# The causal mask of the maxima pass as one full-array matmul per head, in place of two on each half of TensorE's array

### What does this kernel compute?

```python
xn = layernorm(x)
x + attention(xn, w_attn, w_proj) + moe(xn, Wr, W1, b1, W2, b2)

# attention: 16 heads of 16 channels, causal, with a slope per head on the distance
att = q @ k.T / sqrt(16)
att = softmax(att + where(rel <= 0, slopes * rel, -inf))
y = (att @ v) @ w_proj.T

# moe: 8 experts, 2 per token, at most 80 tokens of a batch per expert; h = relu(buf @ W1 + b1), y = h @ W2 + b2
```

### Which lines change?

The mask of a query tile is added for each head of the pair by one matmul over all 128 rows of the array and 128 key columns, from a new tile mask_all that holds the mask and an identity. Before, it was two matmuls of 64 rows and 64 key columns for each head, from the half of the array on which the head's queries lie. The masks of the second pass (L1067) stay as they were. The number of mask matmuls of the maxima falls from 4096 to 2048, and one small constant is loaded at the start.

```diff
@@ attention_phase @@
         maskT = sb("maskT", [P, 2, 2, P], BF16)
+        mask_all = sb("mask_all", [P, 2, P], BF16)
...
-                                 (maskT[:].bitcast(U16), c_maskT), (blank_rows[:], c_blank)):
+                                 (maskT[:].bitcast(U16), c_maskT), (blank_rows[:], c_blank),
+                                 (mask_all[:].bitcast(U16), c_mask_all)):
                     sp.dma_start(dst, src).then_inc(s_w, 16)
...
-                        for half in range(2):
-                            for s in range(2):
-                                rows, key = slice(64 * s, 64 * s + 64), at + qt * P + half * (P // 2)
-                                last = pe.matmul(units[:, M_SLOT[r], s, key:key + P // 2], maskT[rows, 0, half],
-                                                 maskT[rows, 1, half, half * (P // 2):(half + 1) * (P // 2)],
-                                                 start=False, stop=(half == 1), skip_group_check=True)
+                        key = at + qt * P
+                        for s in range(2):
+                            last = pe.matmul(units[:, M_SLOT[r], s, key:key + P], mask_all[:, 0], mask_all[:, 1],
+                                             start=False, stop=True, skip_group_check=True)
                         at += n
                     last.then_inc(m_ready, 1)
...
+        "c_mask_all": bf16_bits(np.stack([mask_k, np.eye(P)], axis=1)),
         "c_maskT": bf16_bits(np.concatenate([halves, halves])),
```

More of the change, by code:

```diff
@@ L89, in next, with attention_phase @@
         return self.before + self.n
-def attention_phase(nc, top, x, waT, wpT, wr, w1, w2, c_krows, c_ident, c_ident32, c_maskT, c_blank, c_tri, c_erank, c_slot, c_token,
+def attention_phase(nc, top, x, waT, wpT, wr, w1, w2, c_krows, c_ident, c_ident32, c_maskT, c_mask_all, c_blank, c_tri, c_erank, c_slot, c_token,
                     b1T, xhl_dram, out, qk_dram, slots, logits, scales, tokens, b1s, routing, senders, blocks, weights):
@@ L191, in _ @@
                 sp.wait_ge(s_rows, 8 * 16)
-                sp.wait_ge(s_w, 7 * 16)
+                sp.wait_ge(s_w, 8 * 16)
             @block.vector
@@ L197, in _ @@
                 dve.memset(scales[:, M_1:M_2 + 1], 0.0)
-                dve.wait_ge(s_w, 7 * 16)
+                dve.wait_ge(s_w, 8 * 16)
                 for n, w in ((M_A, wa32), (M_P, wp32), (M_R, wr32)):
@@ L1681, in _, with program @@
                         down(n, 1, k)
-def program(nc, x, waT, wpT, wr, w1, b1T, w2, b2, c_krows, c_ident, c_ident32, c_maskT, c_blank, c_tri, c_erank, c_slot,
+def program(nc, x, waT, wpT, wr, w1, b1T, w2, b2, c_krows, c_ident, c_ident32, c_maskT, c_mask_all, c_blank, c_tri, c_erank, c_slot,
             c_token, out):
@@ L1706, in program @@
         weights = Weights(nc, top, w1, w2, ring)
-        attention_phase(nc, top, x, waT, wpT, wr, w1, w2, c_krows, c_ident, c_ident32, c_maskT, c_blank, c_tri, c_erank,
+        attention_phase(nc, top, x, waT, wpT, wr, w1, w2, c_krows, c_ident, c_ident32, c_maskT, c_mask_all, c_blank, c_tri, c_erank,
                         c_slot, c_token, b1T, xhl_dram, out, qk_dram, slots, logits, scales, tokens, b1s, routing,
```

### Where does the old version spend its time?

The page is one execution under the profiler, slowest core; times in us unless marked ns, Lnnn a source line. Parts: engine busy times, 40 slices in busy tenths (PEclk is TensorE's granted clock), DMA queues, the critical chain, the costliest instruction groups (busy, mean ns, idle before and its releaser), DMA issues. The chain is left out here.

```text
span 2434.0 us, 64946 instructions
## 1 busy us (share of the span) xinstructions
PE 2206.5 (91%) x24200; PEld 1430.5 (59%) x24200; DVE 1705.1 (70%) x3174; ACT 1569.8 (64%) x2346; POOL 1240.3 (51%) x1753
## 2 busy tenths in 40 slices
PE   2699999999999999998898898599999999999996
PEld 0355555555555555554454454387887888888885
DVE  3789989999999998998988987265634434333333
ACT  1466666667666666666666666487866666666663
POOL 2245444444444455456566653167747737763323
PEclk9899999999999999999999999699999999999998
DMA  2344453444444544544554452468746644643433
GB/s 78 109 156 139 134 167 128 150 156 138 162 140 135 166 135 136 163 148 158 178 160 160 153 170 90 138 166 183 163 79 131 116 76 102 136 80 53 71 51 35
DMA packets 379904, 315.83 MB, mean 130 GB/s; under 512 B 141595, under 2 KB 359825, under 8 KB 379690
## 3 DMA queue, kind: packets, MB, share of 16 engines
q1 hardware_dynamic: 344372, 269.71, 38.1%
q0 software_dynamic: 35328, 43.33, 9.3%
HBM read 141.37 MB, written 162.79 MB: 125 GB/s over the span
## 5 line engine op out<-in xcount | busy, mean ns | idle before, releaser
L892 ACT ACTIVATE probs<-units,scales 128x1024 f32<-128x1024 f32 (+1 forms) x768 | 737.2, 968 | 279.9 <-PE units L1060 243.4
L677 DVE TENSOR_REDUCE maxima<-units 128x2 f32<-128x768 f32 (+3 forms) x1024 | 811.6, 817 | 94.7 <-PE units L1043 94.3
L542 POOL TENSOR_SCALAR_AFFINE_SELECT probs<-probs 128x512 f32<-128x512 f32 x512 | 315.2, 637 | 537.2 <-ACT probs L892 535.7
L1581 DVE TENSOR_TENSOR hs<-relu,hs 128x640 f16<-128x640 f32 x256 | 211.9, 828 | 446.4 <-ACT hs L1551 446.4
L1551 ACT ACTIVATE relu<-ps_h,b1s,scales 128x320 f32<-128x320 f32 x512 | 315.7, 617 | 262.3 <-PE ps_h L1643 258.4
L1643 PE MATMUL ps_h<-xb,w1s 128*128 128x320 f16 x3072 | 464.3, 301 | 11.2 <-DVE w1s L1575 7.5
L1660 PE MATMUL ps_o<-w2s,hs 128*128 128x256 f16 x3840 | 461.8, 273 | 0.0
L1511 POOL DMA_INDIRECT out<-yo,meta x160 | 266.4, 1665 | 288.9 <-DVE yo L1598 248.1
L1660 PEld LDWEIGHTS ps_o<-w2s,hs 128*128 128x128 f16 x3840 | 376.5, 98 | 57.8
L1643 PEld LDWEIGHTS ps_h<-xb,w1s 128*128 128x128 f16 x3072 | 301.6, 98 | 119.7 <-issue 9.8
L1085 PE MATMUL ps_y<-probs,v_ones 128*32 128x512 f32 (+3 forms) x4096 | 332.2, 442 | 7.8 <-DVE y_nrm L700 6.9
(11 more groups left out here) (159 smaller groups left out, 2294.0 us busy)
## 6 DMA issues: line engine op xcount, KB each, us to landing
qk_scratch<-qk_rows SPq DMA_DIRECT2D x128, 256.0 KB, 2.3
q_st<-qk_scratch SPq DMA_DIRECT2D x256, 96.0 KB, 2.3
k_st<-qk_scratch SPq DMA_DIRECT2D x256, 96.0 KB, 2.4
slots<-blank SPq DMA_DIRECT2D x32, 680.0 KB, 3.6
xin<-x SPq DMA_DIRECT2D x32, 512.0 KB, 4.6
xhl_scratch<-xhl SPq DMA_DIRECT2D x32, 512.0 KB
qk_scratch<-qk_rows SPq DMA_DIRECT2D x128, 128.0 KB, 2.1
w_share<-w SPq DMA_DIRECT2D x64, 256.0 KB, 5.4
```

The source lines that it names most:

```text
L542: pool.affine_select(out=own, in_=own, pattern=[[0, HPG], [1, P]], compare_op=ALU.is_ge, fill=0.0, base=0, channel_multiplier=-1).then_inc ...
L677: last = dve.tensor_reduce(maxima[:, g % 2, :, at_q:at_q + 1].rearrange("p s o -> p (s o)"), units[:, M_SLOT[r], :, at:at + n], AX.X, ALU.max)
L892: act.activation(probs[:, g % 2, 2 * jj:2 * jj + 2, r * T:r * T + size], units[:, S_SLOT[r], :, 0:size], ACT.Exp, scale=sc(S_INV)).then_in ...
```

### How fast was the old version?

| | |
|---|---|
| time, median of 3 | 2440.08 us (2436.14 to 2441.31) |
| the profiled execution | 2435.73 us, its span 2434.0 us |
| TensorE (PE) busy | 2206.5 us, 91% of the span |
| TensorE weight loads (PEld) | 1430.5 us, 59% |
| VectorE (DVE) | 1705.1 us, 70% |
| ScalarE (ACT) | 1569.8 us, 64% |
| GpSimd (POOL) | 1240.3 us, 51% |
| mask matmuls of the maxima (L1043) | x4096, 202.4 us, 189 ns each |
| products of the maxima (L1037) | x2048, 286.2 us, 302 ns each |
| reductions of the maxima (L677, DVE) | x1024, 811.6 us, 817 ns each |

### What was expected?

The prediction took TensorE to come nearest to setting the attention stage's pace. Terms of 1.7, 1.5 and 0.7 us a batch made 3.9, 125 us in all; a third absorbed left about 83 us, so 2522 us, range 2475 to 2570.

### Did it help?

Run time went up by 2.0%.

The changed kernel takes 2488.78 us (median of 3, 2488.36 to 2490.28) against 2440.08 us: 48.7 us slower, with a ratio on record of 1.0205 (95% interval 1.0182 to 1.0228; the two medians alone divide to 1.0200). The loss is clear of noise; whether it is more or less than 2% the interval leaves open. The time lies in the attention stage: the first matmul of the expert stage starts at 1563.23 us in the trace before and at 1618.48 us in the trace after, 55.3 us later, and the whole span grows by 53.1 us.

The account below looks back on a forecast made before the run.

Parts of the forecast that it names:

- TensorE is the engine nearest to the pace of the attention stage: Attention stage: TensorE busy 373.1 of 400 us, VectorE 361.7; only about 3 us a batch of TensorE's time is idle.
- A tile's mask goes from 0.06 to 0.114 us: Each query tile's mask: two full matmuls one behind the other take 0.114 us in place of 0.06 us, +0.054 us.
- A passage costs 0.09 to 0.10 us: On TensorE, switching from half-array to full-array matmuls costs 0.10 us, and switching back 0.09 us.
- A mask ahead of a full-array piece only moves the passage: Where full-array work follows the mask, the switch from half-array matmuls only moves ahead of the mask; none is added.
- The sum is 3.9 us a batch: Attention stage: added mask time and new array switches make 3.9 us of TensorE time a batch, 125 us in all.
- 1.7 us of columns: Masks of the 32 query tiles of a batch: +0.054 us each for full matmuls in sequence, 1.7 us a batch.
- 1.5 us of two new passages at each of eight tiles: Where a point's second query tile follows the mask, 8 times a batch: two new array switches each, 1.5 us.
- The third term: Where probability sums on 32-column tiles follow the mask, 8 times a batch: one more switch each, estimated 0.7 us.
- A third of it is absorbed by waits: TensorE's present waits, such as 25.8 us per 1,000 on the exponentials, absorb a third of 125 us; about 83 us remain.
- Without the passages the time would be near 2475 us: Case for the whole kernel: without the array switches alone, the time would be near 2475 us.
- The strongest way to no change: Idle 3 us a batch takes the longer mask almost whole, switches overlap products ahead: about 2442 us; within 0.2%: chance 0.04.

### Why was the prediction right on the side and the sum, and too high in the time?

The main cause of the 48.7 us: a full-array mask (one matmul on all 128 rows) stands among half-array products (pairs of matmuls on 64 rows), so TensorE passes between the two shapes of its array, at about 0.10 us a passage, and the attention stage, in which TensorE is the busiest engine, gets longer with it. What the work holds TensorE, by the distances between the starts of its matmuls, grows by 3.95 us a batch. 1.43 us of it are the doubled columns (measured alone, with the masks widened to 128 columns on the halves); the other 2.5 us, the difference, are nearly all passages, of which a batch has 24 more (24 times 0.10 us make 2.4 us). With sixteen of them taken out again, by issuing both products of a unit first and both masks behind them, and the columns unchanged, the holds fell by 1.75 us and the kernel took 2462.68 us in place of 2488.78; with the doubled columns alone, and no added passage, 2451.97 us.

Step by step, with what the prediction said:

- *TensorE is the engine nearest to the pace of the attention stage.* Right. Its busy share rose from 93% to 97% between 700 and 1,100 us and VectorE's fell from 90% to 87%, with VectorE waiting 157.3 us for the masks in place of 94.3 us.
- *A tile's mask goes from 0.06 to 0.114 us.* Right: two full masks hold TensorE 0.12 us. Half-array matmuls of 64 columns ran in pairs, full ones stand one behind the other.
- *A passage costs 0.09 to 0.10 us, and each lies where the shape changes.* Right: a product of 128 keys held TensorE 0.06 us ahead of half-array masks and 0.16 us ahead of full ones. A mask ahead of a full-array piece only moves the passage, as said: the 0.10 us went from behind the mask to ahead of it.
- *The sum is 3.9 us a batch: 1.7 us of columns, 1.5 us of two new passages at each of eight tiles, 0.7 us of one new passage at each of eight others, ahead of the sums on 32 columns of the array.* Right in the sum, 3.95 us by the holds. The columns were somewhat less, 1.43 us. The sixteen passages were somewhat more, 1.75 us, by the run that took them out. The third term was an estimate and no run isolates it; by the medians of the traces before and after, product and mask at such a tile hold TensorE 0.16 us longer, of which the prediction's terms make 0.14 us. The eight tiles with two passages mattered most: with the full mask at these tiles alone the kernel took 2469.04 us, 30 us above the kernel before.
- *A third of it is absorbed by waits, 83 us remain, 2522 us.* This is the step that failed. The third was taken and not worked out. More than half was absorbed: TensorE's waiting fell by 2.19 us a batch, 55% of the 3.95 us, where a third is 1.3 us. So 48.7 us showed in place of 83, and 2488.78 us lies near the low end of the range of 2475 to 2570 us. The idle time that the prediction had before it would have had room for more: between 700 and 1,100 us TensorE's idle time, by its busy share, fell from 26.92 to 10.66 us of 400, which is from 3.1 to 1.3 us a batch, 1.8 us less. The busy share does not show all of the waiting: it counts each matmul to its modelled end, 0.16 us behind the moment at which the next may start, and by distances between starts TensorE waited 5.36 us a batch before and 3.17 us after. Its products waited for the exponentials 25.8 us in 1,000 before and 9.8 us after, though the exponentials themselves did not get faster (968 ns on the mean before, 967 ns after): TensorE came later and found them done. The Trainium skill, page "Perfetto Trace Analysis", section "Identifying the Most-Contended Engine", says that the matmul busy share is not a good measure of how close a kernel is to the peak of TensorE. For how much TensorE waits it was not a good one here either: 93% busy stood over 12% of waiting (5.36 of 45.54 us). Why it was 55% and not another share remains open.
- *Without the passages the time would be near 2475 us.* Too high, mainly by the same slip, a third absorbed: the doubled columns alone gave 2451.97 us. They held TensorE 1.43 us a batch where 1.7 us were reckoned, and 0.52 us of that reached the length of a batch.
- *The strongest way to no change: the idle time takes nearly everything, and the passages overlap with the products ahead.* It did not come. The passages did not overlap, each showed in the hold of the group ahead of it. The waiting never went to zero, not even with every mask issued twice, where 1.81 us a batch were left at 2554.08 us. A likely reason, not tested, is that waits lie at certain points of the batch and time added at other points passes them by. Of the columns, spread over all tiles, 36% showed, of the columns and passages at the eight tiles of 384 keys 53%; why the share is higher there, or whether it is, was not tried further.

### What carries over to other kernels?

Fewer and larger matmuls are not fewer microseconds: look at the shape of the array in the matmuls ahead and behind. A full-array matmul among half-array ones cost its columns and 0.2 us of passages here, so keep the shape of the neighbours, or group the work of one shape. An added cost on the busiest engine is partly paid out of its waits: here 47 to 64% of what was added to the kernel before, and 40% of what was added to the changed kernel, where the engine was fuller. Nothing in the trace before gave that share outright, so give it a wide range. For the size of the waiting, distances between the starts of groups show more than the busy share does: 5.36 against 3.1 us a batch.

### What did the runs show of the hardware beside it?

- Matmuls on the two halves of the array, two and two, held TensorE 0.06 us for four of 64 columns and 0.11 us for four of 128.
- A full-array mask held the engine 0.12 us ahead of full-array work, 0.22 us ahead of half-array work, and, as the median of the trace after, 0.22 us ahead of the sums on 32 columns of the array.
- The first full-array piece got shorter where a full mask stood ahead of it: the four f32 transposes hold 0.54 us until the next scores (606.25 to 606.79) after the change and 0.59 us behind half-array masks, as the median of each trace. Their load starts 0.05 us ahead of the first of them in the trace after, and 0.01 us before.
